# A depthwise convolution on TensorE in patches of 8 rows by 2 columns with filter bands loaded in groups, and a row transform kept with the frequency outermost

## The chip, the cores and the metric

The kernel runs on all 8 cores of one Trainium2 chip, every core with the same program on its own images and channels; no core talks to another. The metric is the device time in microseconds (us) of the slowest core. The times shown are of single executions; the profile is of one further execution, on its slowest core (core 0).

## The reference, cut to what matters

`x` is 16 images x 512 channels x 64 x 64 in float32. Layer 0 makes a 7x7 filter of its own for every image and channel and convolves with it; layer 1 multiplies spectra of 64 channels at each end.

```python
g = _gn(x)                                            # group norm, 32 groups of 16 channels
key = softmax(einsum('bchw,oc->bohw', g, K_w) + K_b)  # over the 4096 pixels, 49 rows
filters = einsum('bcn,bnk->bck', g, key)              # 512 filters of 7x7 for each image
filters = conv1 @ relu(layernorm(conv0 @ filters))    # 512x512 products over the channels
x = x + depthwise_conv7x7(g, filters)                 # padding 3
f = fft2(_gn(x))                                      # over the last two axes
out[:, :64], out[:, -64:] = f[:, :64] * w1, f[:, -64:] * w2   # 64x64 channel product per frequency
x = x + real(ifft2(out))                              # over (row, column), zero elsewhere
```

The reference indexes the first axis after the batch as the one of which 64 entries are taken at each end, and contracts it with the weights.

## The kernel before, in words

A core has 4 images. For all of them it computes a block of 64 channels that layer 1 needs, and for two of them the 384 remaining channels. The convolution works in steps of 16 channels: 4 block steps for each image and 24 rest steps for each of two, 64 steps in all. The list `ORDER` says which step is n-th. The 64 steps are interleaved with everything else, in three stages, each a `Block` at whose end all engines meet:

- `prepare` (0 to 501 us): four images, each through one chain of group statistics, logits (L840), softmax, gathering of the filters (`eturn` L858, `gather` L868), folding, two dense products (L884) and the layer norm. `SLOT_STEP` gives each of 55 slots a convolution step or none, and tables `PE_AT`, `DVE_AT`, `ACT_AT`, `SP_AT` say which pieces of an image's chain each engine does in a slot. 23 steps lie here.
- `forward` (501 to 641 us): for each pair of images the statistics (L1032), the norm (L1065), the transform over rows (`h_ps`, L1138, copied to `zh` by L1095) and over columns (`w_ps`, L1148, copied to `xh` by L1102), stored to `spec`. `PLACES` puts 13 steps between.
- `mix` (641 to 1009 us): for 33 frequencies in 17 pairs the product with 2 MB of weights each (L1378), then turns and an inverse transform (L1390, L1400, L1407). 28 steps lie here, two in most pairs. The weights are in a ring of 5, loaded by ScalarE's queue.
- `backward` (to 1052 us): the last inverse transform (L1482) and the sum (L1493). No convolution.

One convolution step n goes through all engines. SyncE's queue loads its input, 32 partitions of 2520 floats, into one of XR = 3 slots of `xs` once step n-3 is done (`load`, L195). GpSimd adds the group means on the border (`rims`, L217 and L222) and spreads the filter bands into the weights `ws` (`expand`, L234). ScalarE copies 32 partitions to the next 32, shifted by one column (`copy`, L244); VectorE copies 64 to the next 64, shifted by two (`shift`, L261). TensorE multiplies (`products`, L278): a partition is one of 4 column shifts, 4 channels and 8 rows, an output row is 4 channels by 8 rows (32), and 512 outputs (8 blocks of rows by 64 columns) pass for each of 2 row blocks `s`, 2 column offsets `jq` and 4 quads: 16 products of 128x32 by 128x512 for a step. ScalarE adds the bias (`evacuate`, L253) and SyncE's queue stores (`store`, L201). GpSimd, ScalarE and VectorE prepare two steps ahead, in the order of their queues, but within `prepare` not a step of an image before that image is READY.

The bands are made by VectorE (L763), stored to DRAM (L462) and read back with every row shifted (`bands_in`, L475): for each image 8 DMAs of 32 KB for its block and, for two images, 8 of 192 KB for the rest, in pieces of 128 bytes (256 and 1536 pieces a DMA), all at once after L462. `spectral.load_image` (L309) reads a finished block back for layer 1 in 4 DMAs of 1024 pieces of 256 bytes. In `SP_AT` the bands of an image stand in slot 17 after its start, ahead of that slot's `load` and `store`.

Records: an fp32 product shows as two MATMUL and two LDWEIGHTS records.

```python
order += [i for _, i in rest[:FORWARD_REST] + blocks + rest[FORWARD_REST:]]   # after the 23 of prepare
conv.upto("load", n + XR, ...); conv.store(sp, n)     # SyncE's queue at each step
```

## Time and profile before

| | us |
|---|---|
| three runs | 1055.58, 1056.93, 1062.92 (median 1056.93) |
| profiled execution | 1054.12 |
| its span on core 0 | 1052.1 |
| spans of the other cores | 1039.8 to 1048.1 |
| TensorE (matmul) busy | 687.4 |
| VectorE, ScalarE, GpSimd busy | 425.3, 270.6, 200.3 |

The profile page lists the busy time of each engine, then groups of instructions by line: engine, operation, `out<-in` with shapes, count, busy time, mean duration, and the idle time ahead of them with what ended it ("<-"). PE is TensorE's matmul, PEld its weight load, DVE VectorE, ACT ScalarE, POOL GpSimd, SP SyncE, and SPq or ACTq the issue of a DMA on that queue. PEclk is the granted TensorE clock, where 1.00 is full speed (2.4 GHz) and 0.50 half.

### The profile page before, as it was taken

The page shows a single profiled execution, that of the slowest core. Times are in us where ns is not written, and L with a number is a line of the kernel's source. Part 1 is how long each engine was busy: PE and PEld are TensorE (multiplying, and loading weights), DVE is VectorE, ACT ScalarE, POOL GpSimd, SP SyncE. Part 2 cuts the span into 40 slices and gives each one's busy share as a digit, 9 for nine tenths or more (in the row PEclk, how much of TensorE's full clock was granted, in tenths as well). Part 3 has the DMA queues.
Part 4 walks back from the last instruction along what each step waited for, and adds up shares of the span by engine and source line. Part 5 has one row for each costly group of instructions (what it writes and reads, how often), then busy time and mean ns, then how long its engine had stood idle before and what let it go on. Part 6 is the DMA issues. An engine that isn't in the chain of part 4 may idle for free. (4 is left out here: it accounts for less than half of the span.)

```text
span 1052.1 us, 20437 instructions; the slowest of 8 cores (1039.8 to 1052.1 us)
## 1 busy us (share of the span) xinstructions
PE 687.4 (65%) x9050; PEld 361.2 (34%) x9050; DVE 425.3 (40%) x726; ACT 270.6 (26%) x279; POOL 200.3 (19%) x326
## 2 busy tenths in 40 slices
PE   0176477757765596974694796577575767758654
PEld 0132443324222242431362373334333433333443
DVE  3556748674547536441512413132222322222235
ACT  0010004121222303252353453132224223313100
POOL 2000002111111202061222313022223222220000
PEclk9998568877987778987798798779898888969878
DMA  9707217711296104936447147888677777867667
GB/s 270 208 2 246 74 25 162 253 54 39 49 229 215 54 17 134 198 96 122 143 132 183 46 141 228 272 258 254 218 249 235 260 265 257 246 200 267 214 125 221
DMA packets 90776, 180.43 MB, mean 171 GB/s; under 512 B 56448, under 2 KB 70528, under 8 KB 81344
## 3 DMA queue, kind: packets, MB, share of 16 engines
q1 hardware_dynamic: 86080, 112.02, 38.4%
q10 hardware_dynamic: 4608, 67.11, 19.1%
q8 instruction: 71, 1.16, 0.5%
q14 instruction: 17, 0.14, 0.1%
HBM read 148.11 MB, written 31.00 MB: 170 GB/s over the span
## 5 line engine op out<-in xcount | busy, mean ns | idle before, releaser
L278 PE MATMUL conv_ps<-xs,ws 128*32 128x512 f32 x2048 | 267.7, 664 | 9.7 <-DMA ident<-in_ident 7.1
L261 DVE COPY xs<-xs 64x2512 f32<-64x2512 f32 x64 | 97.4, 1524 | 307.0 <-ACT xs L244 306.6
L244 ACT COPY xs<-xs 32x2516 f32<-32x2516 f32 x64 | 146.3, 2288 | 225.9 <-POOL xs L222 225.2
L217 POOL TENSOR_TENSOR xs<-xs,rowrim 32x512 f32<-32x512 f32 x64 | 73.0, 1140 | 585.4 <-DMA xs<-in_x_steps 519.1
L278 PEld LDWEIGHTS conv_ps<-xs,ws 128*32 128x32 f32 x2048 | 64.7, 120 | 168.7 <-issue 158.8
L234 POOL TENSOR_TENSOR ws<-bands,ch_mask 128x256 f32<-128x256 f32 x128 | 86.9, 695 | 171.7 <-DMA bands<-band 171.7
L579 DVE BATCH_NORM_STATS2 stats<-xt 128x6 f32<-128x512 f32 x128 | 77.3, 677 | 54.1 <-DMA xt<-in_x_pix 53.6
L1378 PE MATMUL m_ps<-xt,xr 128*32 128x64 f32 x3328 | 65.1, 243 | 23.2 <-issue 23.2
L868 PE MATMUL z_ps<-xt,e_t 128*64 128x512 f32 x256 | 68.0, 678 | 17.2 <-ACT e_t L537 16.9
L1378 PEld LDWEIGHTS m_ps<-xt,xr 128*32 128x32 f32 x3328 | 60.4, 126 | 37.4 <-issue 37.4
L667 DVE STREAM_TRANSPOSE xt<-xt 128x1024 f32<-128x1024 f32 x64 | 73.0, 1206 | 0.1
L840 PE MATMUL z_ps<-xt,kws 32*64 32x512 f32 x1024 | 62.4, 644 | 3.0 <-DVE kws L619 3.0
L808 PE MATMUL head_ps<-stats,group_avg 128*128 128x16 f32 x32 | 7.5, 376 | 75.9 <-DVEq L582 75.9
L253 ACT ACTIVATE stage<-conv_ps,cbias 128x512 f32<-128x512 f32 x64 | 43.7, 687 | 52.1 <-PE conv_ps L278 51.2
L1290 DVE COPY xr<-xk 64x256 f32<-64x256 f32 x66 | 25.6, 388 | 72.5 <-PE m_ps L1378 71.4
L1335 ACT COPY yk<-m_ps 128x512 f32<-128x512 f32 x33 | 19.2, 583 | 120.2 <-PE m_ps L1378 120.2
L1400 PE MATMUL t_ps<-ident,yc 128*128 128x128 f32 (+1 forms) x68 | 14.4, 348 | 44.9 <-DVE yc L1300 44.9
L1407 PE MATMUL c_ps<-yt,gw 128*128 128x512 f32 (+1 forms) x34 | 24.5, 811 | 24.8 <-DVE yt L1308 24.8
L884 PE MATMUL tail_ps<-fil,c1w 128*128 128x49 f32 x128 | 25.6, 387 | 23.1 <-DVE fil L744 23.1
L222 POOL COPY xs<-rim 32x108 f32<-32x108 f32 x128 | 39.5, 345 | 0.0
L868 PEld LDWEIGHTS z_ps<-xt,e_t 128*64 128x64 f32 x256 | 19.0, 155 | 58.1 <-issue 31.0
L530 ACT ACTIVATE z<-z_ps,ebias 128x2048 f32<-128x2048 f32 x4 | 7.9, 1968 | 117.1 <-DVE ebias L661 117.1
(133 smaller groups left out, 607.5 us busy)
## 6 DMA issues: line engine op xcount, KB each, us to landing
xt<-in_wts ACTq DMA_DIRECT2D x22, 2048.0 KB, 11.8
xt<-in_x_pix SPq DMA_DIRECT2D x16, 2048.0 KB, 14.6
xs<-in_x_steps SPq DMA_DIRECT2D x64, 315.0 KB, 4.6
y_rest<-stage SPq DMA_DIRECT2D x48, 256.0 KB, 5.0
wk<-in_wts ACTq DMA_DIRECT2D x6, 2048.0 KB, 12.4
xt<-in_wts SPq DMA_DIRECT2D x4, 2048.0 KB, 9.4
spec<-xh SPq DMA_DIRECT2D x2, 2112.0 KB, 7.1
y_blk<-stage SPq DMA_DIRECT2D x16, 256.0 KB, 3.2
```

The lines of the kernel that those rows point to most:

```text
L217: self.nc.gpsimd.tensor_tensor(rows, rows, self.rowrim[0:QP, img, quads].unsqueeze(3).broadcast_to([QP, QUADS, 2, W]), ALU.add).then_inc(s ...
L222: self.nc.gpsimd.tensor_copy(cells[:, :, :, lo:lo + PAD], mean).then_inc(self.rimmed, 1)
L234: self.nc.gpsimd.tensor_tensor(self.ws[:, n % WR, :, s], win.unsqueeze(2).broadcast_to([P, QUADS, QCH, WIN // 2]), self.ch_mask[:].unsquee ...
L244: self.nc.scalar.copy(self.xs[QP:2 * QP, n % XR, :, 0:ERUN - 1], self.xs[0:QP, n % XR, :, 1:ERUN]).then_inc(self.copied, 1)
L253: self.nc.scalar.activation(self.stage[:, n % ST], self.ps[n % 2][:], ACT.Identity, bias=self.cbias[:, img, quad // QUADS:quad // QUADS + ...
L261: self.nc.vector.tensor_copy(self.xs[2 * QP:4 * QP, n % XR, :, 0:ERUN - 2], self.xs[0:2 * QP, n % XR, :, 2:ERUN]).then_inc(self.shifted, 1)
L278: ins = self.nc.tensor.matmul(self.ps[n % 2][QP * q:QP * (q + 1), :], lhs, rhs, start=s == 0 and jq == 0, stop=s == 1 and jq == JQ - 1)
L579: done(v.bn_stats(stats[:, half, c, :], block[:, :, c, :]))
L667: v.transpose(block, block).then_inc(s_turn, 1)
L840: ins = mm(z_ps[TK * h:TK * h + TK, a], kws[part, c, :], x[part, :, h, c, :], start=c == 0, stop=c == CG - 1)
L868: ins = mm(taps_ps[TK * h:TK * h + TK, :], lhs, x[:, i, h].rearrange("p c n -> p (c n)"), start=i == 0, stop=i == TURNS - 1)
L1378: ins = mm(m_ps[kx % 2][QP * q:QP * (q + 1), FCH * m8:FCH * (m8 + 1)], xr[:, kx % 2, m, :], wk[kx % WRING][:, s, m], start=s == 0, stop=s ...
```

## The change

The patch of the convolution becomes 8 rows by 2 columns. A partition is one of 4 column shifts by two columns (JT = 8 shifts of the filter, two of them in the input's own layout), 2 channels and 8 rows; an output row is 2 channels by 2 columns by 8 rows, and 256 outputs pass. A step still has 16 channels, now 8 pairs in two halves of 4. The bands double (PAIRN pairs of channels with 2944 bytes each) and are read in 16 groups of 4 steps into a ring of BR = 6, by the queue of SyncE after `load` and `store`. `ORDER` is made of whole groups: blocks of images 0 to 3 at places 0, 8, 16 and 24 (before 0, 7, 14 and 25). The load of a group is 8 DMAs of 512 pieces of 128 bytes. The images of layer 1 are read back in 2 DMAs of 4096 pieces of 128 bytes. `zh` has the frequency outermost.

```diff
-JQ = 2
-QCH = P // (COPIES * EROWS)
+JW = 2
+WB, WO = WP // JW, W // JW
+PCH = QP // (JW * EROWS)
+HALVES = 2
+PAIRQ = QUADS * HALVES
+GSTEPS = BLOCK_STEPS
+BR = 6
...
-    order += [i for _, i in rest[:FORWARD_REST] + blocks + rest[FORWARD_REST:]]
+    while len(order) % GSTEPS:
+        order.append(group.pop(0)[1])
+    order += [i for _, i in blocks + rest]
...
+    def load_bands(self, sp, g):
+        img, pair, _ = STEPS[ORDER[GSTEPS * g]]
+        sp.wait_ge(self.band_stored, 16 * (img + 1))
+        if g >= BR:
+            sp.wait_ge(self.expanded, 2 * GSTEPS * (g - BR + 1))
+        for e in range(EROWS):
+            row = self.band[img, pair, JW * e:JW * e + WIN]
+            src = bass.AP(row.tensor, row.offset, [[BAND * JW, JT * PCH], [PROW, GPAIRS], [1, WIN]])
+            sp.dma_start(self.bands[e::EROWS, g % BR], src).then_inc(self.bands_in[g % BR], 16)
...
     def rims(self, pool, n):
+        self.nc.gpsimd.tensor_tensor(self.edge[0:QP], ..., self.edge_mask..., ALU.mult)      # before the wait for xs
         pool.wait_ge(self.xs_in[n % XR], 16 * (n // XR + 1))
-        (add on 32x512, two copies of 32x108)
+        (copy of 32x144, add on 32x496, add on 32x144)
...
     def evacuate(self, act, n):
-        self.nc.scalar.activation(self.stage[:, n % ST], self.ps[n % 2][:], ...)
+        for half in range(HALVES):
+            self.nc.scalar.activation(self.stage[:, n % ST, part], self.ps[n % 2][:, part], ...)
...
-    def products(self, pe, n, s):
-        for jq in range(JQ):
+    def products(self, pe, n, half):
+        part = slice(NB // HALVES * half, NB // HALVES * (half + 1))
+        for s in range(2):
             for q in range(QUADS):
-                lhs = self.ws[:, n % WR, q, s].rearrange("p c (e q) -> p (c e) q", q=JQ)[:, :, jq]
-                rhs = self.xs[:, n % XR, q, :]...[:, s:s + KBLK - 1, COPIES * jq:COPIES * jq + W]
+                lhs = self.ws[:, n % WR, pair, 1 - s].rearrange("p c w -> p (c w)")
+                rhs = self.xs[:, n % XR, pair]...[:, s:s + KBLK - 1, 0:WO]
...
     def load_image(self, sp, conv, i):
-        for t in range(T):
+        for o in range(JW):
+            sp.dma_start(self.img[..., WO * o:WO * (o + 1)], src[o])
...
             def bands_in(b):
-                (16 or 8 DMAs)
+                known[0] = b
+            def next_bands(done):
+                last = next((i for i, k in enumerate(ORDER) if STEPS[k][0] > known[0]), NSTEP) // GSTEPS - 1
+                conv.upto("bands", min(last, (done + 1) // GSTEPS + BR - 1), lambda g: conv.load_bands(sp, g))
...
-        zh = sb("zh", [P, 2, FCH, HALFK])
+        zh = sb("zh", [P, HALFK, 2, FCH])
...
-                    src = h_ps[i % 2][:, 0:4 * 2 * HALFK].rearrange("p (c g k) -> p c g k", c=4, g=2)
-                    nc.scalar.copy(zh[:, :, 4 * i:4 * i + 4, :].rearrange("p g c k -> p c g k"), src)
+                    src = h_ps[i % 2][:, 0:4 * 2 * HALFK].rearrange("p (c g k) -> p k g c", c=4, g=2)
+                    nc.scalar.copy(zh[:, :, :, 4 * i:4 * i + 4], src)
...
-                        lhs = zh[:].rearrange("p g c k -> p (g c) k")[:, :, 3 * i + j]
+                        lhs = zh[:, 3 * i + j].rearrange("p g c -> p (g c)")
```

`next_bands` is called at the end of every slot of `prepare`, after its `load` and `store`; in `forward` and `mix` `load_bands` follows each `store`, ahead of a `load_image` in the same place.

## Rows read from the trace of the kernel before

**Rows 1.** The page's first part: busy us, share of the span, instructions.

```profile
PE 687.4 (65%) x9050; PEld 361.2 (34%) x9050; DVE 425.3 (40%) x726; ACT 270.6 (26%) x279; POOL 200.3 (19%) x326
```

**Rows 2.** Windows by stretch: length, then busy us (instructions) of each engine, PEclk, DMA share, GB/s.

```profile
377.60:501.40 123.80, 91.46 (x779) 34.83 (x778) 53.56 (x97) 38.19 (x31) 32.41 (x52) 0.84 0.49 121
501.40:641.20 139.80, 104.33 (x1068) 63.26 (x1068) 40.87 (x65) 61.12 (x82) 36.99 (x65) 0.88 0.45 140
641.20:1003.00 361.80, 249.75 (x5340) 134.68 (x5341) 91.48 (x140) 105.58 (x102) 81.98 (x130) 0.84 0.76 242
```

**Rows 3.** Groups of instructions by line and shape.

```profile
L278 PE MATMUL conv_ps<-xs,ws 128*32 128x512 f32 x2048 | 267.7, 664 | 9.7 <-DMA ident<-in_ident 7.1 <-issue 2.6
L1148 PEld LDWEIGHTS w_ps<-fw,zh 128*128 128x128 f32 x132 | 30.9, 325 | 4.6 <-issue 3.4 <-ACT zh L1095 1.2
L1095 ACT COPY zh<-h_ps 128x264 f32<-128x264 f32 x32 | 12.1, 384 | 6.4 <-PE h_ps L1138 5.3
L1300 DVE COPY yc<-u_ps 128x256 f32<-128x256 f32 x32 | 16.6, 588 | 32.3 <-PE u_ps L1390 32.0
```

**Rows 4.** Timeline, TensorE: start us, length us, engine, line, what, count of records.

```profile
268.18 3.64 PE L278 MATMUL conv_ps<-xs,ws 128*32 128x512 f32 x32
...
540.01 7.18 PE L1148 MATMUL w_ps<-fw,zh 128*128 128x128 f32 x30
...
806.33 1.97 PE L1378 MATMUL m_ps<-xt,xr 128*32 128x64 f32 x128
808.23 1.09 PE L1390 MATMUL u_ps<-ident,yk 128*128 128x128 f32 x8
```

**Rows 5.** Timeline, image 2's stretch; in brackets the idle time before, and its releaser.

```profile
278.12 17.94 SPq L475 DMA_DIRECT2D bands<-band  x16
...
286.37 1.18 POOL L234 TENSOR_TENSOR ws<-bands,ch_mask 128x256 f32<-128x256 f32 x2 [42.75 <-DMA bands<-band]
...
291.98 5.55 PE L868 MATMUL z_ps<-xt,e_t 128*64 128x512 f32 x16 [7.31 <-ACT e_t L537]
...
298.70 6.80 SPq L454 DMA_DIRECT2D xt<-in_x_pix  x4
...
317.14 4.84 DVE L579 BATCH_NORM_STATS2 stats<-xt 128x6 f32<-128x512 f32 x8 [15.12 <-DMA xt<-in_x_pix]
```

**Rows 6.** Timeline, TensorE in `prepare`, images 1 and 3.

```profile
227.39 3.64 PE L278 MATMUL conv_ps<-xs,ws 128*32 128x512 f32 x16
...
417.23 3.68 PE L868 MATMUL z_ps<-xt,e_t 128*64 128x512 f32 x8 [8.54 <-ACT e_t L537]
```

**Rows 7.** Timeline, the end of `prepare` and the first work of `forward`.

```profile
479.01 5.69 SPq L475 DMA_DIRECT2D bands<-band  x8
484.86 4.03 SPq L309 DMA_DIRECT2D xt<-y_blk  x4
...
500.34 0.34 SPq L201 DMA_DIRECT2D y_rest<-stage  x1
...
501.43 4.84 DVE L1032 BATCH_NORM_STATS2 st<-xt 128x6 f32<-128x512 f32 x8 [0.33 <-PEq L315]
```

**Rows 8.** The chain that ended last: start us, length us; each issues one DMA of 512 pieces.

```profile
1012.34 0.63 SPq L1471
...
1020.46 1.21 SPq L1471
```

**Rows 9.** Timeline, `forward`, between the two pairs of images.

```profile
575.40 4.85 DVE L1032 BATCH_NORM_STATS2 st<-xt 128x6 f32<-128x512 f32 x8 [4.41 <-DMA xt<-y_blk]
```

**Rows 10.** Timeline, one pair of frequencies in `mix`.

```profile
847.24 0.34 SPq L195 DMA_DIRECT2D xs<-in_x_steps  x1
...
855.70 1.04 POOL L217 TENSOR_TENSOR xs<-xs,rowrim 32x512 f32<-32x512 f32 x1 [14.09 <-DMA xs<-in_x_steps]
...
857.22 2.29 ACT L244 COPY xs<-xs 32x2516 f32<-32x2516 f32 x1 [8.24 <-POOL xs L222]
...
862.22 0.94 PE L1400 MATMUL t_ps<-ident,yc 128*128 128x128 f32 x4 [2.14 <-DVE yc L1300]
```

More of the change, by code:

```diff
@@ L85, in order_steps @@
     rest = [(READY[b], FIRST[b] + BLOCK_STEPS + i) for b in range(OWN) for i in range(REST_STEPS)]
-    order, slots = [], []
+    order, slots, group = [], [], None
     for s in range(READY[-1]):
         free = s >= START[-1] + PERIOD or s % PERIOD in CONV_AT
-        ready = next((x for x in (blocks, rest) if x and x[0][0] < s), None) if free else None
+        if len(order) % GSTEPS == 0:
+            group = next((x for x in (blocks, rest) if x and x[0][0] < s), None)
+        ready = group if free else None
         slots.append(len(order) if ready else None)
@@ L172, in __init__ @@
         self.cbias_set = sem("cbias_set")
[L173 removed]
+        self.band_stored = sem("band_stored")
+        self.bands_in = [sem(f"bands_in{i}") for i in range(BR)]
+        self.edged = sem("edged")
         self.rimmed = sem("rimmed")
@@ L180, in __init__ @@
         self.stored = [sem(f"stored{i}") for i in range(ST)]
-        self.next = {name: 0 for name in ("load", "rim", "expand", "copy", "shift")}
+        self.next = {name: 0 for name in ("load", "bands", "rim", "expand", "copy", "shift")}
     def upto(self, name, last, step):
-        while self.next[name] <= min(last, NSTEP - 1):
+        while self.next[name] <= min(last, (NSTEP // GSTEPS if name == "bands" else NSTEP) - 1):
             step(self.next[name])
@@ L482, in in_last @@
                     load()
+            known, done = [-1], [-1]
             pieces = {"band_out": band_out, "bands_in": bands_in}
@@ L497, in step @@
                     conv.store(sp, n)
+                    done[0] = n
+                next_bands(done[0])
             for j in range(NCH):
@@ L980, in steps @@
                     conv.store(sp, n)
+                    conv.upto("bands", (n + 1) // GSTEPS + BR - 1, lambda g: conv.load_bands(sp, g))
                     if n + 1 == BLOCK_DONE[-1]:
@@ L1250, in steps @@
                     conv.store(sp, n)
+                    conv.upto("bands", (n + 1) // GSTEPS + BR - 1, lambda g: conv.load_bands(sp, g))
             for g in range(2):
@@ L1512, in layer0_constants @@
     ident = np.eye(P, dtype=f)
-    row = EROWS - 1 - i % EROWS
+    row, col = EROWS - 1 - i % EROWS, i % QP // (PCH * EROWS)
+    above, below = row < PAD, row >= PAD
+    edge = np.zeros((P, EDGE), bool)
+    for k in range(KBLK):
+        pad = above if k == 0 else below if k == KBLK - 1 else np.zeros(P, bool)
+        edge[:, 2 * k], edge[:, 2 * k + 1] = pad | (col == 0), pad | (col == 1)
+    edge[:, 2 * KBLK], edge[:, 2 * KBLK + 1] = above, below
     return {"ident": ident, "group_avg": group_avg, "all_avg": np.full((P, P), 1 / P, f), "peer": peer,
```

262 lines of the change are left out of this document (136 added, 126 removed).

## The prediction

> **What bounds the kernel now.** I read the page first. No engine fills the span: TensorE is busy 65% of it, VectorE 40%, the others less [rows 1]. The four stages therefore have to be read one by one, in the windows view [rows 2]. TensorE is busy 91 of 124 us for the last image of `prepare`, 104 of 140 in `forward`, 250 of 362 in `mix`; nowhere is the DMA share over 0.76. Everywhere it is a chain through several engines that counts, and TensorE's work is in it where the chain passes TensorE. Next the groups [rows 3]: the convolution is 2048 records and 267.7 us, 39% of TensorE's busy time, and `w_ps` has weight loads of 325 ns. Then the timeline, place by place [rows 4 to 7, 9, 10], for who waits for whom, and the issues on SyncE's queue [rows 5, 7, 8], because the change puts more on it.
>
> **The products.** A step has 32 records before and after, but each passes 256 outputs instead of 512. At full clock a step takes 3.64 us, 114 ns a record [rows 4]. Records of the same 128x32 weights with 64 outputs follow each other in 1.97/128 = 15 ns [rows 4], so issue and weight loading don't limit a record of 256. A step becomes 1.85 us, and the group 267.7 becomes about 134 us: TensorE's busy time falls by 134. The bounds are 0 (a record is limited by something else) and 134. What of it reaches the end is worked out by stage.
>
> **`prepare`, image 1 (145 to 252 us).** Where half a step at half clock (16 records, 3.64 us [rows 6]) and half a step at full clock (1.8) stand between the statistics and their root, 1.8 + 0.9 = 2.7 us go. The rest of its steps lies beside VectorE and transfers. I take 3 (0 to 6).
>
> **Image 2.** Three things. A half step stands ahead of the bias fold, which VectorE wants before the largest logit: 1.8 us. Then the bands. Before, 16 DMAs hold SyncE's queue for 17.94 us from 278.12; the four loads of `x_pix` behind them begin at 298.70; and VectorE waits 15.12 us for them, until 317.14 [rows 5]. GpSimd waits for the bands too (until 286.37), its `rims` of the next step behind that wait, ScalarE's `copy` behind `rims`, the copy of `e_t` behind `copy`, and TensorE stands for 7.31 us [rows 5]. Now image 1's block begins at place 8, not 7: the step that is spread while the bands arrive is a rest step of image 0 with bands in SBUF since long, and `rims` of place 8 is queued ahead of the wait. So the 7.31 go. SyncE has 16 DMAs of 512 pieces in place of 8 of 256 and 8 of 1536, 8192 pieces for 14336. At the price below (0.68 each) they take 11 us: from 276 to 287, and `x_pix` follows if its buffers are free. They are, since `gather` isn't stopped. The first two parts arrived 18.4 us after their issue (298.7 to 317.1) and would at 287 + 18 = 305: 12 earlier, or up to 15 if they meet less traffic. I take 14; the 7.3 lie inside it, not beside it. Behind it half a step at the root again, 2.7. Together 1.8 + 14 + 2.7 = 18.5 (8 to 22).
>
> **Image 3.** The same half step (1.8) and the same standstill at `e_t`, here 8.54 us [rows 6], in which no `x_pix` is at stake: 10 (3 to 11). From 430 on each slot has a step, about ten to 485, and TensorE is nearly always busy. All of it would give 19 us. But a ring of 3 slots of `xs` has its own round: load landing 4.6 (the page's median), `rims` 1.6, `copy` 2.3, `shift` 1.5, products 3.64, in all 13.6 us for 3 steps, 11.8 with the products halved. That is 0.6 a step, 6 us. Between 6 and 19 I take 11.
>
> **The burst at its end.** Against this: the last slot but one of `prepare` makes image 3's bands known, and `next_bands` issues groups 6 to 10 at once, 40 DMAs of 512 pieces; before there were 8 of 256 (5.69 us [rows 7]). An issue of 512 pieces takes 0.63 us with the rings empty and 1.21 with them full [rows 8]; 14336 pieces in 17.94 us [rows 5] are 1.25 ns each, or 0.64 us for 512. I take 0.68: 27 us. `load_image` with 8192 pieces instead of 4096 takes 8 us for 4.03. Behind the burst stands the store of the last step, and all engines meet only after it: VectorE's first work of `forward` follows that store by a microsecond (500.34, 501.43) [rows 7]. Before, SyncE had 21.3 us from the bands' first issue to that store (ScalarE's evacuation was late). Now it has 8 + 1 + 27 = 36. That is 15 lost (8 to 30). Nothing covers it, since the others have finished.
>
> **`forward`.** `w_ps`: its 128x128 weight load takes 325 ns, and a record 7.18/30 = 239 ns; with the weights of `u_ps`, contiguous, a record of equal size takes 1.09/8 = 136 ns [rows 3, 4]. With the frequency outermost the weights are contiguous: 132 x 0.103 = 13.6 us, nearly all on the path, 6.8 a pair. The convolution steps among the columns give 2 x 1.8 a pair. Among the rows they give as much, but ScalarE's copy of `zh` now gathers its 264 elements from PSUM with 66 elements between neighbours. It takes 384 ns. A copy of 256 elements by VectorE that scatters them takes 588 [rows 3]; between 384 and 700 I take 600, and then ScalarE sets the rows: 16 x (0.60 + 0.08) + 2 x 3.1 (copy and evacuation) = 17 us for 18 before. So rows -1, columns -10 for each pair.
>
> The Trainium skill ("SBUF — State Buffer", Door 1) says that SBUF is read in lines of 16 bytes and PSUM in lines of 8, and that a stride which crosses them costs. By that rule the weight load gains and the copy loses, as in the sum; with the copy at its old 384 ns the rows would give 4 us more for each pair.
>
> Between the pairs there is a new order. Before, VectorE took up pair 1 at 575.40, when image 3 had landed [rows 9]. Now image 3's last block step is one place earlier, in the columns of pair 0, 27 us after the rows began. But 8 band DMAs (5.4 us), 8192 pieces of the image (8.5), `spec` (2 MB, 7) and only then the load of the step after next are in the queue, whose `shift` VectorE has ahead of the statistics. By these terms they begin 57 us after the rows' begin and not 60: -3. A step at half clock before the variance (5.86 becomes 3): -3. Then rows -2 and columns -9, and at the end group 14's pieces ahead of the loads of `spec`: +3. In all -14 (-28 to -5).
>
> **`mix`.** The round of a pair runs: step n done, load of step n+3 (847.24), `rims` at 855.70, `copy`, `shift`, VectorE's copy of `yc`, turns at 862.22 [rows 10], product, inverse, second half of step n+2. TensorE has idle time ahead of the turns in 15 of 17 pairs (2.14 us here). Only that second half lies in the round: 0.9 us at full clock, 1.8 at half, as after idle time; the other three halves are beside the load. `rims` costs some 0.2 more. I take 1.2 for each of 13 pairs, 16 us (8 to 45, the latter if the load isn't late). Bands cost nothing here, as one group alone (15) is left.
>
> **`backward`** is unchanged: 0 (±3).
>
> **Costed at nothing.** The second activation of `evacuate` (0.2 to 0.3 us a step) is covered by ScalarE's idle time ahead of the products in `mix` and `prepare`; uncovered, 64 x 0.25 = 16. GpSimd's `edge` runs before its wait for the load. The border matrices and bias columns are of a few hundred elements.
>
> **The sum.** -3 - 18.5 - 10 - 11 + 15 - 14 - 16 + 0 = -57.5. The profiled execution's 1054.1 becomes 996.6. The median of the three runs is 2.8 above it, so the forecast is 999 us.
>
> **Rivals.** *SyncE's queue is the bound* (0.20). An issue costs 1.2 us, as with full rings [rows 8]. The burst is 48 and not 27 (+21), image 2's bands end 8 later (+8), four groups in `forward` cost 4 each, of which half is late (+8): 1036. For it speaks that these DMAs follow each other; against it the 0.64 in rows 5.
>
> *The whole step counts in `mix`* (0.16). If the load isn't what the pair waits for, a pair gives 1.5 halves more, 3.7 in all: 13 x 2.5 = 32 more, 967. For it speak pairs with only 2 us of idle time; against it that pairs have any.
>
> *The clock* (0.09), slower than before. After idle time TensorE works at half clock (16 records in 3.64 us [rows 6], 32 in the same 3.64 when busy [rows 4]). The change makes bursts shorter and gaps no shorter. TensorE's work is then (687.4 - 267.7) + 133.9 = 553.6 us at the present 0.83; it is 687.4 again at 0.67, the point from which this decides. At 0.60 it is 765, 211 more than forecast, of which half is on the path: 999 + 105 = 1104. Against it: the gaps ahead of the long runs of products go too.
>
> *The products don't get shorter* (0.04): without the terms of image 1, the half steps, the ten dense steps and `mix`, and 7 in `forward` (3 + 3.6 + 2.7 + 11 + 16 + 7 = 43), 1042. The 15 ns of rows 4 speak against it.
>
> **How the numbers follow.** Forecast 0.51, its own range 978 to 1020; the rivals 0.20, 0.16, 0.09 and 0.04. The range of 965 to 1038 takes in the first two rivals. This kernel's measurement can tell about 1% from no change: 1046 to 1067 is the same. The clock's case and the upper end of the queue's share the rest: faster 0.85, same 0.07, slower 0.08.
>
> **What would show it.** Right: conv records near 300 ns, L278 busy near 135; LDWEIGHTS of `w_ps` near 190 ns; `zh` copies near 600; no wait of 7 us at `e_t`; 40 issues of bands at the end of `prepare` and idle engines behind them; `forward` from about 475 on; a pair in `mix` at 20.5 us for 22. Wrong: bands' issues above 1 us, a granted clock under 0.75, or pairs of 18 us.

## The result and the profile after

Median of four runs each: 1072.1 us (1067.3 to 1074.1) for the kernel after, 1057.6 (1055.6 to 1062.9) for the one before; ratio 1.0123, interval 1.0073 to 1.0173. The change makes the kernel slower by 1.2%, where 999 us, 5.5% faster, was predicted. The profiled execution took 1074.1 us, its span on core 1 is 1072.3.

The first part of the page, to be read against [rows 1]:

```profile
PE 595.2 (56%) x9058; PEld 373.5 (35%) x9058; DVE 438.1 (41%) x710; ACT 279.1 (26%) x343; POOL 253.4 (24%) x390
```

TensorE lost 92 us of busy time and the kernel became longer. GpSimd has 53 us more. The windows, against [rows 2] (length, then busy us of each engine, PEclk, DMA share, GB/s):

```profile
375.80:523.10 147.30, 77.98 (x781) 38.78 (x780) 53.74 (x89) 35.34 (x40) 32.54 (x53) 0.71 0.64 125
523.10:663.00 139.90, 73.50 (x1068) 53.78 (x1068) 42.79 (x66) 64.13 (x96) 53.17 (x84) 0.74 0.58 159
663.00:1024.50 361.50, 206.43 (x5342) 143.93 (x5342) 100.57 (x141) 109.75 (x130) 102.29 (x156) 0.77 0.76 244
```

Image 3's stretch grew from 124 to 147 us; `forward` and `mix` kept their length to a microsecond although TensorE has 31 and 43 us less to do in them. The groups, against [rows 3]:

```profile
L321 PE MATMUL conv_ps<-xs,ws 128*32 128x256 f32 x2048 | 161.3, 464 | 16.9 <-DMA ident<-in_ident 13.0 <-issue 3.9
L1189 PEld LDWEIGHTS w_ps<-fw,zh 128*128 128x128 f32 x132 | 17.5, 209 | 9.8 <-ACT xh L1143 6.6 <-issue 1.6 <-ACT zh L1136 1.3
L1442 PE MATMUL t_ps<-ident,yc 128*128 128x128 f32 x64 | 16.5, 406 | 87.2 <-DVE yc L1342 87.2
L1136 ACT COPY zh<-h_ps 128x264 f32<-128x264 f32 x32 | 11.7, 382 | 9.1 <-PE h_ps L1179 8.6
```

Products and weights did become shorter as meant. The third line tells more: TensorE stands 87 us ahead of the turns of `mix`, each time for VectorE. Before, it stood there for 44 us:

```profile
L1400 PE MATMUL t_ps<-ident,yc 128*128 128x128 f32 x64 | 13.9, 355 | 44.2 <-DVE yc L1300 44.2
```

What it saves in `mix`, it waits.

Then the timeline. The end of `prepare`, against [rows 7]:

```profile
482.11 6.77 SPq L351 DMA_DIRECT2D xt<-y_blk  x2
488.92 4.53 SPq L211 DMA_DIRECT2D xs<-in_x_steps  x1
493.50 0.42 SPq L221 DMA_DIRECT2D y_rest<-stage  x1
494.03 27.46 SPq L232 DMA_DIRECT2D bands<-band  x40
...
522.24 0.42 SPq L221 DMA_DIRECT2D y_rest<-stage  x1
...
523.07 4.85 DVE L1073 BATCH_NORM_STATS2 st<-xt 128x6 f32<-128x512 f32 x8 [32.49 <-PEq L357]
```

The 40 band DMAs take 27.46 us, and every engine waits for the store behind them. Note the second line: the issue of one load of `xs` takes 4.53 us, where it takes 0.33 with nothing ahead. It stands behind 8192 pieces of an image. The stretch of image 2, against [rows 5]:

```profile
283.72 0.42 SPq L221 DMA_DIRECT2D y_rest<-stage  x1
284.19 12.37 SPq L232 DMA_DIRECT2D bands<-band  x16
...
296.61 4.95 SPq L494 DMA_DIRECT2D xt<-in_x_pix  x4
...
313.50 3.07 DVE L617 BATCH_NORM_STATS2 stats<-xt 128x6 f32<-128x512 f32 x5 [13.51 <-DMA xt<-in_x_pix]
```

TensorE's wait of 7.31 us for `e_t` is gone, but the bands begin only behind the slot's store, at 284, and `x_pix` follows 2 us earlier than before and has landed 3.6 us earlier (313.50 for 317.14). Image 3, in which TensorE should have been free of waits:

```profile
419.95 11.73 SPq L351 DMA_DIRECT2D xt<-y_blk  x2
431.72 4.75 SPq L211 DMA_DIRECT2D xs<-in_x_steps  x1
...
440.07 0.33 POOL L252 COPY xs<-rim 32x144 f32<-32x144 f32 x1 [25.90 <-DMA xs<-in_x_steps]
...
446.86 0.59 PE L930 MATMUL tail_ps<-fmv,all_avg 128*128 128x1 f32 x2 [12.27 <-DVE fmv L746]
...
458.63 0.59 PE L934 MATMUL tail_ps<-ln_s,all_avg 128*128 128x1 f32 x2 [7.62 <-DVE ln_s L756]
```

One load of `xs`, issued late behind an image, stops GpSimd's rims, with them ScalarE's copy, VectorE's shift, and behind the shift VectorE's layer norm, for which TensorE stands 12 us. Up to there it had been ahead. On the median of the eight cores its first dense product (`tail_ps<-fil,c0w`) ends 35.3 us after the image's exponent, for 42.4 before, and the second (`tail_ps<-fil,c1w`) 44.0 us after the first, for 28.3 before. Last, between the pairs of `forward`, against [rows 9]:

```profile
571.65 5.47 SPq L232 DMA_DIRECT2D bands<-band  x8
...
577.23 4.50 SPq L351 DMA_DIRECT2D xt<-y_blk  x2
581.77 4.50 SPq L1036 DMA_DIRECT2D spec<-xh  x1
586.32 0.43 SPq L211 DMA_DIRECT2D xs<-in_x_steps  x1
...
594.87 0.33 POOL L252 COPY xs<-rim 32x144 f32<-32x144 f32 x1 [19.86 <-DMA xs<-in_x_steps]
...
599.02 2.28 DVE L303 COPY xs<-xs 64x2504 f32<-64x2504 f32 x1 [21.52 <-ACT xs L284]
...
601.33 4.26 DVE L1073 BATCH_NORM_STATS2 st<-xt 128x6 f32<-128x512 f32 x7
```

The statistics of pair 1 don't wait for their image but for the shift of a step that is queued ahead of them.

To compare the runs by stage I took the same marks on all eight cores of each profiled execution and the median of the eight: A to the exponent of image 3; B from there to the first statistics of `forward`; C to the last statistics of pair 1; D to the last copy of `xh`; E to the first copy of `zt`; F from the first to the last `zt`; G to the end.

```
                            A      B      C      D      E      F      G   clock
before                  396.3  100.7   78.0   53.5   48.4  326.0   37.7   0.83
after                   394.7  125.4   81.9   44.3   47.8  327.1   37.4   0.75
e1  zh only             400.8  100.2   73.2   46.9   49.9  324.3   38.0   0.82
e2  half products       395.1  103.0   72.0   47.6   49.1  318.9   37.6   0.77
e3  bands spread        388.3  103.6   81.4   43.9   47.7  336.0   38.1   0.76
e4  image 256           391.0  121.0   80.3   43.9   48.2  328.1   42.7   0.76
e5  rims after shift    385.9  102.8   83.1   43.9   48.6  333.1   40.7   0.76
e6  bands two a step    393.9  107.6   77.1   44.3   45.8  326.5   43.0   0.75
e7  products twice      396.2  123.7   83.4   48.1   47.4  333.6   42.5   0.82
e8  xs load first       382.2  110.1   84.2   43.5   48.5  334.9   43.2   0.76
e9  one activation      388.4  107.6   76.4   43.0   43.9  325.4   43.4   0.77
e10 light border        385.3  106.4   74.2   42.9   45.0  322.1   42.9   0.77
e11 e6 and e5           388.2  108.0   77.2   43.2   44.5  323.2   39.9   0.76
e12 image 3 on ScalarE  389.1  107.9   72.1   44.2   45.5  322.6   43.0   0.76
e13 image 2 too         393.1  111.2   72.7   44.6   46.5  326.8   38.3   0.76
e14 four slots          379.9  104.1   66.4   39.8   46.4  284.6   35.2   0.78
e15 e13 and e14         379.6  101.8   67.0   39.6   45.5  284.2   35.5   0.79
e16 e15, twice          388.8  102.0   70.5   43.7   45.5  300.4   35.3   0.84
e17 after, four slots   381.7  122.7   62.6   43.0   49.5  273.5   34.7   0.79
e18 five slots          376.3   98.5   68.8   39.7   46.5  280.1   36.9   0.79
```

A and G vary by some 5 us between kernels that are the same there (e6 and e11 in A, e12 and e13 in G); B to E are steadier, and F differs by 4.2 between e12 and e13, which are the same there. (In e6's profiled execution cores 0 to 3 were granted a clock of 0.70; the one shown is that of cores 4 to 7, whose stages B to F lie within 1.0 us of those shown.) From before to after: A -1.6, B +24.7, C +3.9, D -9.2, F +1.1.

### The profile page after: what moved, and what is told of

Its sections match the earlier page's. It is cut to its first block and busy times, and to the rows that moved or that the text cites. A ratio compares the mean times of both kernels' runs of the same rounds, so it can differ in the third digit from the quotient of the medians.

```text
span 1072.3 us, 20643 instructions; the slowest of 8 cores (1048.7 to 1072.3 us)
## 1 busy us (share of the span) xinstructions
PE 595.2 (56%) x9058; PEld 373.5 (35%) x9058; DVE 438.1 (41%) x710; ACT 279.1 (26%) x343; POOL 253.4 (24%) x390
## 3 DMA queue, kind: packets, MB, share of 16 engines
q8 instruction: 71, 1.16, 0.5%
## 5 line engine op out<-in xcount | busy, mean ns | idle before, releaser
L303 DVE COPY xs<-xs 64x2504 f32<-64x2504 f32 x64 | 107.9, 1689 | 297.5 <-ACT xs L284 297.0
L284 ACT COPY xs<-xs 32x2512 f32<-32x2512 f32 x64 | 146.0, 2285 | 220.2 <-POOL xs L260 219.4
L321 PE MATMUL conv_ps<-xs,ws 128*32 128x256 f32 x2048 | 161.3, 464 | 16.9 <-DMA ident<-in_ident 13.0
L252 POOL COPY xs<-rim 32x144 f32<-32x144 f32 x64 | 26.9, 420 | 511.8 <-DMA xs<-in_x_steps 511.8
L275 POOL TENSOR_TENSOR ws<-bands,ch_mask 128x256 f32<-128x256 f32 x128 | 95.3, 761 | 103.4 <-DMA bands<-band 103.4
L881 PE MATMUL z_ps<-xt,kws 32*64 32x512 f32 x1024 | 68.3, 695 | 3.0 <-DVE kws L657 3.0
L256 POOL TENSOR_TENSOR xs<-xs,edge 32x496 f32<-32x496 f32 x64 | 66.9, 1045 | 0.0
L295 ACT ACTIVATE stage<-conv_ps,cbias 128x256 f32<-128x256 f32 x128 | 53.5, 471 | 48.1 <-PE conv_ps L321 47.0
L247 POOL TENSOR_TENSOR edge<-rim,edge_mask 32x160 f32<-32x160 f32 x64 | 30.0, 469 | 110.6 <-DVE rim L683 64.6
L1442 PEld LDWEIGHTS t_ps<-ident,yc 128*128 128x128 f32 (+1 forms) x68 | 10.9, 198 | 96.3 <-DVE yc L1342 95.6
```

Of the source, the lines that this page charges most:

```text
L247: self.nc.gpsimd.tensor_tensor(self.edge[0:QP], pairs.broadcast_to([QP, PAIRQ, EDGE]), self.edge_mask[0:QP].unsqueeze(1).broadcast_to([QP, ...
L256: self.nc.gpsimd.tensor_tensor(rows, rows, self.edge[0:QP, :, 2 * KBLK:].unsqueeze(3).broadcast_to([QP, PAIRQ, 2, WO - 1]), ALU.add).then_ ...
L275: self.nc.gpsimd.tensor_tensor(dst[:, o], wins[:, o].unsqueeze(2).broadcast_to(shape), self.ch_mask[:].unsqueeze(1).unsqueeze(3).broadcast ...
L284: self.nc.scalar.copy(self.xs[QP:2 * QP, n % XR, :, 0:ERUN - 1], self.xs[0:QP, n % XR, :, 1:ERUN]).then_inc(self.copied, 1)
L295: self.nc.scalar.activation(self.stage[:, n % ST, part], self.ps[n % 2][:, part], ACT.Identity, bias=self.cbias[:, img, pair // PAIRQ, hal ...
L303: self.nc.vector.tensor_copy(self.xs[2 * QP:4 * QP, n % XR, :, 0:ERUN - 2], self.xs[0:2 * QP, n % XR, :, 2:ERUN]).then_inc(self.shifted, 1)
```

## The experiments

Ratios are to the kernel before, with their 95% intervals. One per cent is 10.6 us, and the intervals are 3 to 9 us to either side, so two runs whose intervals overlap are not told apart by their times; where the stage table is used beside them, the text says so.

**Parts of the change by themselves, in the kernel before.** e1, `zh` alone:

```diff
-        zh = sb("zh", [P, 2, FCH, HALFK])
+        zh = sb("zh", [P, HALFK, 2, FCH])
```

> The kernel before with one part of the change alone: zh has the frequency outermost. My theory: the weight load of w_ps falls from 325 ns to some 190 and a record from 239 to 133 ns as in the kernel after, the copy of zh keeps its 384 ns, and 132 x 0.1 = 13 us go, all on the path: about 1044 us, ratio 0.987. The rival, that another wait of the columns (VectorE's shift, the convolution step among them) takes its place as it did in the kernel after, whose forward took as long as before: under 4 us, ratio 0.996 to 1.000.

Measured 0.9886 (0.985 to 0.9923), 12 us. C and D lose 11.4 us. The rows of the loads and copies:

```profile
L1148 PEld LDWEIGHTS w_ps<-fw,zh 128*128 128x128 f32 x132 | 15.7, 191 | 6.6 <-issue 3.4 <-ACT xh L1102 1.5 <-ACT zh L1095 1.2
L1095 ACT COPY zh<-h_ps 128x264 f32<-128x264 f32 x32 | 11.9, 380 | 6.3 <-PE h_ps L1138 5.3
```

The term of 13.6 us was right; the copy costs nothing more. e2, products of half the length:

```diff
-                    :, s:s + KBLK - 1, COPIES * jq:COPIES * jq + W]
-                ins = self.nc.tensor.matmul(self.ps[n % 2][QP * q:QP * (q + 1), :], lhs, rhs, ...)
+                    :, s:s + (KBLK - 1) // 2, COPIES * jq:COPIES * jq + W]
+                ins = self.nc.tensor.matmul(self.ps[n % 2][QP * q:QP * (q + 1), part], lhs, rhs, ...)
```

> The kernel before with products of 256 columns for 512; each half of the outputs then gets one of the two blocks of rows, so half of the sum is left out. Nothing else is changed: bands, loads, border and image as before. It measures what shorter products are worth by themselves. The prediction's terms for them (3 + 3.6 + 2.7 + 11 + 7 + 16) would give 43 us: 1014, ratio 0.96. My theory now, that the ring of inputs and the chain through GpSimd, ScalarE and VectorE set the pace wherever steps follow each other, and that only the half steps between statistics and root count: 8 to 15 us, ratio 0.987 to 0.992. The clock's rival: the granted clock falls from 0.83 to some 0.75 and the time stays within 0.3%.

0.981 (0.9763 to 0.9856), 20 us: less than half of the prediction's terms, more than my second theory. They come from C and D (11.9) and F (7.1); in `prepare` (A and B) there is nothing, +1.1. In `mix` much of what the products save is waited for again, 73 us ahead of the turns for the 45 before:

```profile
L1401 PE MATMUL t_ps<-ident,yc 128*128 128x128 f32 (+1 forms) x68 | 17.2, 402 | 72.7 <-DVE yc L1301 72.7
```

If the two good parts add, they are worth 32 us together, and the rest of the change costs 32 plus 13. No run has both alone.

**What costs it: the issue of bands.** e3, one group ahead for five, at all three places:

```diff
-conv.upto("bands", (n + 1) // GSTEPS + BR - 1, lambda g: conv.load_bands(sp, g))
+conv.upto("bands", (n + 1) // GSTEPS + 1, lambda g: conv.load_bands(sp, g))
```

> The kernel after, with the bands one group ahead of the steps and not five: the last slot but one of prepare issues 8 band DMAs for 40, and mix issues five groups for one. My theory: the 32 DMAs of 0.69 us that are gone from the end of prepare are 22 us on the path, and SyncE's queue has room for them in mix, so 1050 us, ratio to the kernel before 0.993; prepare ends near 501. The rival, that every group costs as much in mix because the next load of xs stands behind it and each pair waits for a load: 15 of the 22 us come back, 1065, ratio 1.007.

0.9984 (0.9951 to 1.0017), 15 us under the kernel after. B loses 21.8 us, F gains 8.9. Both were at work: the burst is on the path in full, and four groups more in `mix` cost 9 of it again. e6, the eight DMAs of a group two behind each store:

```diff
+UNITS_A_STEP = EROWS // GSTEPS
-        for e in range(EROWS):
+        g, e = divmod(unit, EROWS)
-conv.upto("bands", (n + 1) // GSTEPS + BR - 1, ...)
+conv.upto("bands", UNITS_A_STEP * (n + 1) + 2 * EROWS - 1, ...)
```

> The kernel after with two band DMAs behind each store for 8 behind each fourth (16 ahead at the beginning, so about as far ahead as in e3). If what e3 keeps of the loss is the 5.5 us for which a group holds SyncE's queue, ahead of the next load of xs: that load then waits 1.4 us at most, forward's first part (80.7 us from statistics to statistics in e3, 74.0 before) and the pairs of mix (297 us for twelve, 285 before) lose some 5 and 6 us: 1043, ratio 0.987. The rival, that it is the transfer of the 128-byte pieces on the rings and not the issue that delays the loads: within 4 us of e3, 1050 to 1057.

0.9909 (0.9874 to 0.9944). F falls by 9.5 us to 326.5 and C by 4.3, while B is 4 us longer: a group in one piece was the cost. e6 spreads the issues and the transfers alike, so it doesn't say which of the two held the loads. Between the pairs of `forward` it still looks so:

```profile
559.35 4.91 SPq L352 DMA_DIRECT2D xt<-y_blk  x2
...
564.31 3.95 SPq L1037 DMA_DIRECT2D spec<-xh  x1
568.31 0.43 SPq L212 DMA_DIRECT2D xs<-in_x_steps  x1
...
578.97 0.33 POOL L253 COPY xs<-rim 32x144 f32<-32x144 f32 x1 [18.87 <-DMA xs<-in_x_steps]
...
583.12 2.34 DVE L304 COPY xs<-xs 64x2504 f32<-64x2504 f32 x1 [18.35 <-ACT xs L285]
```

**The images.** e4, the same bytes in 4096 pieces of 256:

```diff
-        src = ...rearrange("(c o h w) -> o h c w", o=JW, h=H, w=WO)
+        src = ...rearrange("(t c h w) -> t h c w", t=JW, h=H, w=W)
```

> The kernel after, with the images of layer 1 read back in 2 DMAs of 2048 pieces of 256 bytes for 4096 of 128; the pixels come in another order, so layer 1 computes on permuted images. My theory: an image's issue falls from some 7 us (11.7 for the first) to 4, the loads of xs behind them go out earlier, TensorE's waits of 12.3 and 7.6 us for VectorE near 447 and 459 shrink, 2.5 us go at the end of prepare and 2 between the pairs of forward: 8 to 14 us in all, about 1061, ratio to the kernel before 1.003. The rival, that the time after is the burst and the rounds of mix alone: within 3 us of the kernel after, ratio 1.010 to 1.014.

1.0079 (1.0043 to 1.0116), 5 us under the kernel after, of which B shows 4.4: between the two theories, and with intervals that overlap. e8, images behind the slot's load and store:

```diff
                 for piece, b in work:
-                    piece(b)
+                    if piece not in late: piece(b)
                 (load and store)
+                (the pieces of late)
```

> The kernel of e3 with the reading back of images 0 to 2 behind the load and the store of its slot in prepare, and not ahead of them. My theory: the loads of xs near 432 and 443 go out 7 to 11 us earlier, TensorE's waits of 12.3 and 7.6 us near 447 and 459 shrink by some 8 us together, and at the end of prepare the store comes out 7 us earlier: 6 to 10 us, 1045, ratio 0.990. The rival, that the load's own queue still holds the image's 8192 pieces when the next load comes, so that one slot later the same wait appears: within 3 us of e3, 1050 to 1056.

1.0007 (0.998 to 1.0034), no gain on e3. The rival held, and the rows say why:

```profile
410.04 4.61 SPq L351 DMA_DIRECT2D xt<-y_blk  x2
414.69 4.84 SPq L211 DMA_DIRECT2D xs<-in_x_steps  x1
```

The next slot's load stands behind the image all the same. e12 takes another queue for image 3 (on top of e11, below):

```diff
-                    if n + 1 == BLOCK_DONE[-1]:
-                        spectral.load_image(sp, conv, IMGS - 1)
+                if b == 0:                      # ScalarE, behind the columns of pair 0
+                    spectral.load_image(act, conv, IMGS - 1)
```

> The kernel of e11 with image 3 read back by ScalarE's queue, after its last copy of the columns of pair 0, and not by SyncE's ahead of spec and of the load of xs. In e6 the statistics of pair 1 begin at 76.3 us of forward behind a shift whose input was issued at 59.1 and landed at 69.8, while the image's 8192 pieces were in the same queue. My theory: that load lands 5 us after its issue, the shift is done by 68, and the image, issued 5 us later on a queue of its own, lands at about 68: 6 us less, ratio 0.006 under e11. The rival, that the image itself now is late, since the pieces take their time on any queue: no change or up to 4 us more.

0.9832 (0.9794 to 0.9871), 0.5% under e11; C falls by 5.1 us. The statistics begin at 570.21, still right behind a shift (568.72 to 570.18), but its load was issued at once. Yet GpSimd had it 9.4 us later and not 5, with no image ahead of it in its queue and one on ScalarE's:

```profile
550.88 12.30 ACTq L352 DMA_DIRECT2D xt<-y_blk  x2
...
553.26 0.33 SPq L212 DMA_DIRECT2D xs<-in_x_steps  x1
562.61 0.33 POOL L253 COPY xs<-rim 32x144 f32<-32x144 f32 x1 [11.88 <-DMA xs<-in_x_steps]
```

The same for image 2 at the end of `prepare`, where ScalarE issues it and SyncE doesn't:

```diff
-17: ["bands_in", "spectral2"]           # SP_AT
+17: ["spectral2"]                       # ACT_AT
```

> The kernel of e12 with image 2 also read back by ScalarE's queue, in the last slot but one of prepare. If SyncE's queue sets the end of prepare (image 2 holds it for 6.6 us there and the load of xs behind it for 4.2), the stage ends 6 to 10 us earlier: ratio to the kernel before 0.975. If the transfer of the pieces sets it, or ScalarE's copy behind the 6.6 us on its own queue, the stage ends within 2 us of e12, ratio 0.982 to 0.985.

0.9847 (0.9801 to 0.9892): nothing. B is 3 us longer, not shorter. That doesn't clear SyncE's queue. On all eight cores of both runs `forward` begins some 2 us after the last store on that queue, and the first twelve band DMAs ahead of it took 10.0 us in e13 for 8.3 in e12 (medians), now that the image's pieces were issued beside them. What the queue gained by giving the image away, it lost in part on the bands; the rest isn't accounted for.

**The chain of a step in `mix`.** One pair of the kernel after, against [rows 10]:

```profile
852.52 0.34 SPq L211 DMA_DIRECT2D xs<-in_x_steps  x1
...
857.70 0.34 POOL L252 COPY xs<-rim 32x144 f32<-32x144 f32 x1 [17.30 <-DMA xs<-in_x_steps]
...
859.55 2.28 ACT L284 COPY xs<-xs 32x2512 f32<-32x2512 f32 x1 [5.16 <-POOL xs L260]
...
861.87 2.07 DVE L303 COPY xs<-xs 64x2504 f32<-64x2504 f32 x1 [6.85 <-ACT xs L284]
862.54 1.78 POOL L260 TENSOR_TENSOR xs<-xs,edge 32x144 f32<-32x144 f32 x1
863.97 1.03 DVE L1342 COPY yc<-u_ps 128x256 f32<-128x256 f32 x2
...
865.05 1.11 PE L1442 MATMUL t_ps<-ident,yc 128*128 128x128 f32 x4 [6.18 <-DVE yc L1342]
```

Load, border, copy, shift, `yc`, turns: in this pair TensorE waits for the sum of them. The shift and GpSimd's add on the next step's sides overlap, and both are longer than alone (1.46 and 0.54). e5, on top of e3, keeps them apart:

```diff
             def ahead(n):
+                pool.wait_ge(conv.shifted, n)
                 conv.rims(pool, n)
```

> The kernel of e3 (bands spread) with one wait more in mix: GpSimd begins the rims of step n only when VectorE's shift of step n-1 is done. In mix 11 of 27 shifts take 2.28 us for 1.46, each where it overlaps GpSimd's adds on the border of the next step, and VectorE's copy of yc and the turns of that pair stand behind it. My theory, that the two engines slow each other: these shifts return to 1.46 to 1.55, the pairs lose 0.75 us each, 8 us in all: 1045, ratio to the kernel before 0.990. The rival, that the round is set by the second step's load and border and not by this shift: the wait makes that step's copy later, and the time stays or grows by up to 5 us, 1053 to 1058.

0.9908 (0.9873 to 0.9943). Every shift of `mix` is back at 1.46, yet F shows 2.9 us and not 8, which is within F's spread; the rest of the difference to e3 lies in stages that are the same in both, so it isn't the wait's. With e6:

> The kernel of e6 with the wait of e5 (rims of a step in mix behind the shift of the step before). Each was 0.7% below e3. If they act in different places, they add: ratio to the kernel before 0.984, 1038 to 1040. But the medians over the cores' traces give e5 only 3 us in mix, so the second reading is 0.988, and if one wait stands in the other's place, it is e6 again, 0.991.

0.9883 (0.9836 to 0.993), F 3.3 us under e6: nearest to the second reading, though neither the time nor F tells e11 from e6. Then the two things that I had costed at nothing. One activation for two:

```diff
-        for half in range(HALVES):
-            self.nc.scalar.activation(self.stage[:, n % ST, part], self.ps[n % 2][:, part], ...)
+        self.nc.scalar.activation(self.stage[:, n % ST], self.ps[n % 2][:], ...)
```

> The kernel of e6 with one activation of 512 columns in evacuate for two of 256; the second half of the channels then gets the bias of the first. The prediction costed the second activation at nothing in prepare and mix. If that is right, the time is within 2 us of e6, ratio to the kernel before 0.989 to 0.993. If it is uncovered, 0.15 to 0.3 us for each of 64 steps go, 10 to 16 us, ratio 0.977 to 0.981.

0.9891 (0.9843 to 0.994), not told apart from e6: as costed, and the 10 to 16 us of the other reading are excluded. And GpSimd's border with a copy and one add, without `edge` and without the add on the sides:

> The kernel of e6 without GpSimd's product of edge and without its add on the sides; the cells at the ends of the rows then lack their border terms. Between the landing of a load and ScalarE's copy GpSimd then has 1.36 us and not 1.90, and the op that overlaps VectorE's shift of 2.28 us is gone. If the border is what eats the products' gain in mix (7 us by e2, of which 1 too many came back): 11 pairs x (0.54 + 0.8) is 14 us there and some 5 in forward, ratio 0.975. If the landing of the loads sets the rounds and a later wait takes the place: 3 to 6 us, ratio 0.985 to 0.988.

0.9792 (0.9748 to 0.9835), 12 us under e6, between the two readings: B to F lose 10.7 us together, of them F 4.4 and C 2.9, and the rest is in A, where I can't tell it from the spread. "`rims` costs some 0.2 more" was the wrong size: GpSimd's border has 1.9 us between landing and copy for 1.5 before, and the ops left out, with what they slow, are worth about 10 us.

**Is it TensorE at all?** e7, each set of products issued twice in the kernel after:

```diff
-        for s in range(2):
+        for s in (0, 1, 0, 1):
```

> The kernel after with every product of the convolution issued twice, the second set overwriting the first, so TensorE's work is as before the change. If shorter products are worth as much here as in the kernel before (e2: 20 us), the time is 1092, ratio 1.033. If the clock gives it back, the granted clock rises from 0.75 to 0.83 and the time is within 5 us of the kernel after. If the waits that the change added have swallowed the gain altogether, it is within 5 us too, but with the idle time ahead of the turns in mix fallen by some 40 us.

1.026 (1.0223 to 1.0297), 14 us above the kernel after, the clock back at 0.82. Neither 20 nor 0: here 134 us of work at full clock are worth 14. Part of it fills waits: TensorE's idle time ahead of the turns falls from 88 to 51 us. With the clock back and the time longer, the lower clock of the kernel after isn't what makes it slow.

**The landing of the loads.** e14, one more slot of `xs` on top of e12:

```diff
-XR, WR, ST = 3, 4, 3
+XR, WR, ST = 4, 4, 3
```

> The kernel of e12 with XR = 4: a fourth slot of xs, so each load is issued one step earlier. (With the bands in a ring of six groups, 24 KB a partition, there is room for its 10 KB; the kernel before holds 32 KB of bands.) If the landing of the loads, some 7 us of a pair's 23 in mix, sets the rounds, TensorE's idle time ahead of the turns (74 us in e12) falls under 25, mix loses 25 to 45 us and prepare's tail some 5: ratio 0.945 to 0.96. If something else takes its place at once (ScalarE's copy of 2.29 us and evacuation, the transfers, which are at 0.75 of the DMA engines in mix): under 8 us, ratio 0.976 or more.

0.9143 (0.9104 to 0.9182): 73 us, more than I expected. F falls by 38, C to E by 9, and A, B and G, with their spread, by 21. The group of the turns in e14, against 87.2 in the kernel after and 73.9 in e12:

```profile
L1444 PE MATMUL t_ps<-ident,yc 128*128 128x128 f32 x64 | 14.2, 360 | 33.9 <-DVE yc L1344 33.9
```

With e13's edit too:

> e13 and e14 together, the version meant to beat both kernels. If their gains lie in different places they add: ratio 0.94 to 0.96. If the fourth slot already hides what e13 gives at the end of prepare, it is e14's within 0.3%.

0.9102 (0.9068 to 0.9136), the fastest, some 962 us for 1057; from e14 it isn't told apart. The same with the products twice:

> e15 with every product of the convolution issued twice, as in e7. In e7 the doubled work cost 14 us where the loads were waited for. If TensorE is on the path once the loads are hidden, it costs far more, 35 to 60 us above e15; if other engines' chains still set the rounds, 10 to 20 as in e7.

0.9478 (0.9449 to 0.9507), 40 us above e15. With the loads hidden TensorE's work is worth almost three times what it was in e7. The slot in the kernel after and nothing else:

> The kernel after with XR = 4 and nothing else changed: the bands are still issued eight at a time and 40 at the end of prepare. If slot and bands act apart from each other, the 7% between e12 and e14 come off the ratio of the kernel after, 1.012: 0.94 to 0.95. If the groups of 8 DMAs hold the loads back so that a fourth slot can't run ahead, it gives half of that at most: 0.975 or more.

0.9297 (0.9232 to 0.9361): 87 us for one figure, and at least as much as on top of e12. It is the cleanest of these runs, as nothing else differs from the kernel after. C gives 19 and F 54 of it, A 13, with its spread; B gives 3 and keeps its burst (122.7). The rows of GpSimd's wait for the loads, before, after and in e17:

```profile
L217 POOL TENSOR_TENSOR xs<-xs,rowrim 32x512 f32<-32x512 f32 x64 | 73.0, 1140 | 585.4 <-DMA xs<-in_x_steps 519.1
...
L252 POOL COPY xs<-rim 32x144 f32<-32x144 f32 x64 | 26.9, 420 | 511.8 <-DMA xs<-in_x_steps 511.8
...
L252 POOL COPY xs<-rim 32x144 f32<-32x144 f32 x64 | 30.7, 479 | 359.8 <-DMA xs<-in_x_steps 359.8
```

The first of them was on the page before the prediction. TensorE's idle time ahead of the turns falls from 87 to 13 us. The loads don't land sooner: their median in the stretch of F is 9.2 us for 6.4; they are issued a step earlier. F is 11 us shorter than in e14, which has band DMAs and e5's wait there. GpSimd waits for the shift for 154 us in e14 and the turns still stand for 34, which points to e5's wait, but e15 without that wait wasn't run. And five slots, with BR = 3:

> e15 with XR = 5 and WR = 5, and the ring of bands cut to BR = 3 groups. If loads are still waited for with four slots (35 us of idle time ahead of the turns in e15), 5 to 15 us more go: ratio 0.897 to 0.905. If the DMA engines, at 0.9 of their time in e15's mix, are the bound now, the time stays: 0.907 to 0.914, and a bands ring of three groups may cost some microseconds.

0.91 (0.9019 to 0.9182), e15 again. In the stretch of F GpSimd waits for loads for 8 us, for 25 in e15 and 41 in e12, and the turns still stand for 34 us: the loads are no longer what is waited for there. WR and BR changed with XR in this run, so a cost of the shorter ring of bands could hide a small gain. In e15's `mix` the DMA share is 0.91, where it was 0.74 before:

```profile
635.00:924.00 289.00, 189.83 (x4753) 126.49 (x4752) 93.75 (x126) 101.78 (x121) 80.06 (x138) 0.81 0.91 280
```

The same bytes in 289 us for 327 would by themselves raise 0.74 to 0.84. That the transfers are the next bound is argued from this row, not shown.

## Why the prediction was wrong

It took 73 us too few. By its own terms, with the stage table:

- *The products.* A step at full clock takes 1.93 us for the 1.85 forecast. The group is 161 and not 134, since more of it runs at half clock (granted 0.75 for 0.83); e2, with the products alone changed, has 159 at 0.77. Mechanism right, size off.
- *Image 1 and 2* (-21.5): A shows -1.6. The step that failed is "from 276 to 287". In the kernel before the bands stood ahead of the slot's load and store [rows 5]; `next_bands` stands behind them, and I had the diff's line that says so in front of me. They ran from 284 to 297. The 7.31 at `e_t` did go, but what VectorE waits for is `x_pix`, and it came 3.6 us earlier and not 12. The 7.5 us for shorter half steps didn't show either: e2 has -1.2 in A, within the spread.
- *Image 3 and its dense steps* (-21): B without the burst is 103.6 in e3 for 100.7. The standstill at `e_t` went, and 7 us of gain were there at the end of the first dense product; the 16 us lost between the two dense products took them and more. Two steps failed. The ten steps were taken to be TensorE's; by e2 half products are worth nothing in B. And their round was counted with the page's median landing of 4.6 us, where loads behind an image need 3.9 to 4.8 us for their issue alone. Moving the load ahead of the image (e8), moving images to another queue (e13) or a fourth slot (e17) leaves the stretch between the two dense products at 42 us or more, and five slots (e18) at 35, for 28 before, so what sets it stays open.
- *The burst* (+15): its length was right (27 forecast, 27.46). From the slot's first DMA to the last store it is 40.1 us (482.11 to 522.24) for the 36 forecast and 21.3 before, as the load behind the image takes 4.5 us and not 1, and it begins 3 us later: 22, as e3 shows (21.8).
- *`forward`* (-14): C and D give -5.3. The contiguous weights are right (e1: 12 for 13.6). The copy of `zh` at 600 ns is wrong: it takes 382, and took 384 [rows 3]. The Trainium skill's rule ("SBUF — State Buffer", Door 1) agrees with the weight load's rows, 325 to 191 ns in e1. Read for ScalarE's copy, as the prediction read it, it doesn't agree: a stride of 66 elements in PSUM costs nothing here. If e1 and e2 add, C should be 67.2; it is 81.9. The failed step is "27 us after the rows began": image 3's last block step came at 36, and the load behind bands, image and `spec` took 8.5 us to land, not 4.6. The statistics of pair 1 began 66 us after the rows on the profiled core, for the 57 forecast and 60 before. e6, e11 and e12 give 10 of the 15 back.
- *`mix`* (-16): +1.1. Products are worth 7.1 there (e2), so 1.2 a pair was more than twice too much. The border's ops and the shift that they slow cost about as much: without them F is 4.4 us shorter and the whole time 12 (e10); what the slowed shift alone costs, 2.9 us in e5, is within F's spread. TensorE's records at half clock may take a part; it wasn't isolated. The forecast pair of "20.5 for 22" had a wrong base too: twelve pairs lie between the copies of `zt` at 681.9 and 967.1, 23.8 each.
- *Costed at nothing*: right for the activation (e9).
- *The rivals.* The clock fell to 0.75, but its point was 0.67, and TensorE's busy time did fall by 92 us; by e7 it isn't the loss. SyncE's queue is the right place, though not by the mechanism named: an issue in the burst cost 0.69 us as forecast, not 1.2 (whether full rings made the 1.21 of [rows 8] no run shows). What counted was who stood behind it, above all the next load of `xs`. The whole step doesn't count in `mix`: e2 has 7.1 us there, less than the forecast's 16 and not more. The products did get shorter.
- *The signs.* Of those named, no wait of 7 us at `e_t`, the 40 issues and the idle engines behind them came. The conv records are 464 ns on the mean for 300, `forward` begins at 523 for 475, and the clock, at 0.746, is just under the 0.75 that was named as a sign of being wrong.

Under the terms for the products lies one error: they took TensorE's steps off a path that the round of the inputs sets, from the end of a step over the load into its slot to the products of the step that uses it. That round was in the prediction, for ten steps of `prepare` and for the pairs of `mix`, but its length was taken as given and the products' share in it too large. By e17 it bound the pairs of `mix` and the first part of `forward`, 73 of the 87 us; it did not bind the end of `prepare`. The terms for the products sum to 43 us: they are worth 20 with three slots (e2) and 40 with four (e16). So the change did hold a gain of that size, behind a wait that it left in place. The ring of bands takes 24 KB a partition for the 32 KB of all bands before, which with what was free leaves room for the fourth slot's 10 KB. In the kernel before a fourth slot was not run, and by the sizes of its tensors it has no room for one, so what the slot is worth without the change stays open.

## What to carry to other kernels

Where an engine waits in nearly every round for the same load, raise the depth of that ring by one before anything is made shorter: a saving on an engine that waits is paid out only when the wait is gone (14 us for the doubled products in e7, 40 in e16). Count a DMA on a queue by its pieces and by who stands behind it: a load behind 8192 small pieces held the queue for 3.9 to 4.8 us where its own issue takes 0.33, and moving it a place forward only moves the wait. Spread bursts of issues into every step, and don't put one ahead of a point at which all engines meet: here that cost 22 us.

## What the runs showed of the hardware

- The issue of 512 pieces of 128 bytes takes 0.69 us in a row of 40, and 1.16 in a row of 8 right behind an image's 8192 pieces (9.31 us at the end of `prepare` in e8). In a row of 12 it takes 0.69 in e12, and 0.83 in the same place beside an image on ScalarE's queue (e13).
- A copy by ScalarE of 264 elements a partition out of PSUM takes 380 to 384 ns whether its neighbours are 1 or 66 elements apart.
- VectorE's shift (64x2504 after, 64x2512 before) takes 1.46 us alone. Before, it takes up to 1.56 beside GpSimd's copies of 32x108 and the spreading of bands, and 1.73 to 2.40 in the five places where it meets the add on 32x512 and these copies. After, it takes 2.27 to 2.52 in the 15 places where it meets the adds on 32x496 and 32x144 and the spreading; the 32x144, two elements of each run of 35, then takes up to 1.79 for 0.54. Kept apart, in `mix`, every shift is back at 1.46 (e5).
- The mean granted clock was 0.83 with TensorE busy for 687 us, 0.75 with 595, 0.77 with the products halved alone (e2), 0.82 with them doubled again (e7) and 0.84 in e16.
